# Router products of the normalised rows, made in the mix stage and not in the first layer norm

### Which function is being tuned?

```python
xn = layernorm(x)                                    # 6250 rows of 256
x = x + gnn(xn, src, dst, edge_weight) + mix(xn)     # gnn: scatter-add over 100000 edges, two products
xt = layernorm(x)
logits = xt @ Wr + br                                # Wr: 256 x 8
top_p, top_idx = top_k(softmax(logits), 2)           # two of 8 experts for each row
...                                                  # expert products, weighted sum, added to x
def mix(x):
    ...                                              # keys and values, normalised, folded into w1
    h = gelu(ret @ w1 + b1)
    return h @ w2 + b2 + x
```

### What was edited?

The 98 narrow products (two for each tile) leave the loop of the first layer norm. They are made in the mix stage instead, right behind the second mix product of the same tile, into eight more columns of its bank, from the turned tile that the mix stage has in its ring. VectorE scales them into `XL` tile by tile, and adds the parts with the means and the constant once after the last tile. The ring's next load now waits for those products too and is issued two steps later. The router's part of `Wm2` (four transposes of 128 columns, then narrow products) is made beside key steps 12 and 16, and not at the start of the edge stage.

```diff
         def keys_tensor(e):
-            ... (transposes of Wm2 and the router's column products, in the first steps)
+            yield
+            yield
+            yield
+            added = columns_steps(e)
...
+                if i in COLUMNS_AT:          # (12, 16)
+                    next(added)
                 yield
@@ mix_tensor, down(t)
-                e.matmul(bank[6 + t % 2][:, 0:DE], ones_b, b2_b, start=False, stop=True).then_inc(s_mfp, 1)
+                e.matmul(bank[6 + t % 2][:, 0:DE], ones_b, b2_b, start=False, stop=True)
+                for q in range(KC):
+                    k = e.matmul(bank[6 + t % 2][:, DE:DE + NX], xnT_ring[:, c % 2, q, j * P:(j + 1) * P], Wr[:, q, :],
+                                 start=(q == 0), stop=(q == KC - 1))
+                k.then_inc(s_mfp, 1)
@@ tensor_edges, first layer norm
-            def router_rows(t):
-                e.wait_ge(s_xnT, t + 1)
-                for q in range(KC):
-                    k = e.matmul(bank[1][:, t * NX:(t + 1) * NX], xnT[:, q, t * P:(t + 1) * P], Wr[:, q, :],
-                                 start=(q == 0), stop=(q == KC - 1))
-                k.then_inc(s_rx, 1)
-
             for t in range(NT):
-                if t == CT:
-                    e.wait_ge(s_cols, 6)
-                    e.wait_ge(s_w, WEIGHTS)
-                if t >= CT:
-                    router_rows(t - CT)
                 e.wait_ge(s_xn, t + 1)
...
-            for t in range(NT - CT, NT):
-                router_rows(t)
@@ keys_vector
-                if i == 0:
-                    ... (router part of Wm2, wsum, means)
-                if i == 1:
-                    e.wait_ge(s_rx, NT)
-                    ... (XL = (ve + 1) * products of all tiles, + means)
-                if i == 2:
-                    ... (XL += constant)
+                if i == COLUMNS_AT[1] + 1:
+                    e.wait_ge(s_rp, 2)
+                    ... (router part of Wm2, wsum, bsum, one_more = ve + 1)
@@ mix_vector
                         e.wait_ge(s_mfp, t + 1)
-                        e.tensor_tensor(XE[:, t, :], XE[:, t, :], bank[6 + t % 2][:, 0:DE], ALU.add).then_inc(s_mfin, 1)
+                        ps = bank[6 + t % 2]
+                        vec.done(e.tensor_scalar(XL[:, t, :], ps[:, DE:DE + NX], one_more[:, t:t + 1], None, ALU.mult))
+                        vec.wait()
+                        e.tensor_tensor(XE[:, t, :], XE[:, t, :], ps[:, 0:DE], ALU.add).then_inc(s_mfin, 1)
+            ... (means, XL += means, XL += bsum, .then_inc(s_rv, 1))
@@ mix_scalar, load(c)
                 if c >= 2:
                     e.wait_ge(s_mh, KC * (c - 1))
+                    e.wait_ge(s_mfp, 4 * (c - 1))
@@ product_scalar
             e.wait_ge(s_mh, KC * NCH)
+            e.wait_ge(s_rv, KC + 3)
```

More of the change, by code:

```diff
@@ L175, in gps_layer @@
         shift = small(NT)
-        WORK = 12660
+        one_more = small(NT)
+        WORK = 12668
         third = region("third", NT * D, late)
@@ L216, in gps_layer @@
         wsum = work(NX)
-        tmp_at = KC * (3 * D + D + DE + P + D + DE) + 2 * D + D + 4 * HD + 2 * KC * NX + NX
+        bsum = work(NX)
+        tmp_at = KC * (3 * D + D + DE + P + D + DE) + 2 * D + D + 4 * HD + 2 * KC * NX + 2 * NX
         xn_ring = work(2, CT, D)
@@ L282, in gps_layer @@
         s_ham = sem("ham")
-        s_rx, s_rp, s_rv = sem("rx"), sem("rp"), sem("rv")
+        s_rp, s_rv = sem("rp"), sem("rv")
         s_xnTd, s_xr = sem("xnTd"), [sem(f"xr{i}") for i in range(2)]
@@ L398, in gps_layer, with columns_steps @@
         q_full = E // QE
-        RX_SUM = NT * NX
-        def keys_tensor(e):
+        def columns_steps(e):
             e.wait_ge(s_w, WEIGHTS)
-            e.wait_ge(s_xnT, NT)
+            e.wait_ge(s_cols, 6)
             for j in range(KC):
                 for q in range(KC):
-                    k = e.transpose(bank[5][:, j * D + q * P:j * D + (q + 1) * P], Wm2[:, q, j * P:(j + 1) * P], ident)
+                    k = e.transpose(bank[1][:, j * D + q * P:j * D + (q + 1) * P], Wm2[:, q, j * P:(j + 1) * P], ident)
             k.then_inc(s_rp, 1)
-            yield
             yield
@@ L415, in keys_tensor @@
                 for j in range(KC):
-                    e.matmul(bank[1][:, RX_SUM + (2 + q) * NX:RX_SUM + (3 + q) * NX], kvs[:, j, q * P:(q + 1) * P], Wr[:, j, :],
+                    e.matmul(bank[0][:, (2 + q) * NX:(3 + q) * NX], kvs[:, j, q * P:(q + 1) * P], Wr[:, j, :],
                              start=(j == 0), stop=(j == KC - 1))
@@ L419, in keys_tensor @@
                 for q in range(KC):
-                    k = e.matmul(bank[1][:, RX_SUM + i * NX:RX_SUM + (i + 1) * NX], ones[:, :], rows[:, q, :],
-                                 start=(q == 0), stop=(q == KC - 1))
+                    k = e.matmul(bank[0][:, i * NX:(i + 1) * NX], ones[:, :], rows[:, q, :], start=(q == 0), stop=(q == KC - 1))
             k.then_inc(s_rp, 1)
             yield
+        COLUMNS_AT = (12, 16)
+        def keys_tensor(e):
+            yield
+            yield
+            yield
+            added = columns_steps(e)
             def kv_add(t):
@@ L568, in tensor_edges @@
                 k.then_inc(s_colp, 1)
-            def router_rows(t):
-                e.wait_ge(s_xnT, t + 1)
-                for q in range(KC):
-                    k = e.matmul(bank[1][:, t * NX:(t + 1) * NX], xnT[:, q, t * P:(t + 1) * P], Wr[:, q, :],
-                                 start=(q == 0), stop=(q == KC - 1))
-                k.then_inc(s_rx, 1)
-            for t in range(NT):
-                if t == CT:
-                    e.wait_ge(s_cols, 6)
-                    e.wait_ge(s_w, WEIGHTS)
-                if t >= CT:
-                    router_rows(t - CT)
+            for t in range(NT):
                 e.wait_ge(s_xn, t + 1)
@@ L642, in keys_vector @@
             centre(heads(Wkv[:, 0, :]))
-            for q in range(KC):
-                e.tensor_scalar(Wrb[:, q, :], Wr[:, q, :], cols[:, 4, q:q + 1], None, ALU.mult).then_inc(s_rv, 1)
             yield
@@ L647, in keys_vector @@
             centre(heads(bkv))
-            e.wait_ge(s_rp, 1)
-            e.tensor_copy(kvs.rearrange("p a b -> p (a b)"), bank[5][:, :]).then_inc(s_rv, 1)
             yield
@@ L671, in keys_vector @@
             yield
-            by_tile = lambda v: v.unsqueeze(2).broadcast_to((P, NT, NX))
-            to_tiles = lambda v: v.unsqueeze(1).broadcast_to((P, NT, NX))
-            means = kvs.rearrange("p a b -> p (a b)")[:, 0:NT * NX].rearrange("p (a b) -> p a b", b=NX)
             for i in range(NT + 4):
-                if i == 0:
-                    e.wait_ge(s_rp, 2)
[L679 to L683, removed]
-                if i == 1:
-                    e.wait_ge(s_rx, NT)
[L686 to L691, removed]
-                if i == 2:
-                    vec.done(e.tensor_tensor(XL, XL, to_tiles(bank[1][:, RX_SUM + NX:RX_SUM + 2 * NX]), ALU.add))
+                if i == COLUMNS_AT[0] - 1:
+                    for q in range(KC):
+                        e.tensor_scalar(Wrb[:, q, :], Wr[:, q, :], cols[:, 4, q:q + 1], None, ALU.mult).then_inc(s_rv, 1)
+                if i == COLUMNS_AT[0] + 1:
+                    e.wait_ge(s_rp, 1)
+                    e.tensor_copy(kvs.rearrange("p a b -> p (a b)"), bank[1][:, :]).then_inc(s_rv, 1)
+                if i == COLUMNS_AT[1] + 1:
+                    e.wait_ge(s_rp, 2)
+                    e.tensor_copy(Wm2[:, :, D:DE], bank[0][:, 2 * NX:4 * NX].rearrange("p (a b) -> p a b", b=NX)).then_inc(s_rv, 1)
+                    vec.done(e.tensor_copy(wsum, bank[0][:, 0:NX]))
+                    vec.done(e.tensor_copy(bsum, bank[0][:, NX:2 * NX]))
+                    vec.done(e.tensor_scalar(one_more, ve, 1.0, None, ALU.add))
                     vec.wait()
@@ L773, in mix_vector @@
                         e.wait_ge(s_mfp, t + 1)
-                        e.tensor_tensor(XE[:, t, :], XE[:, t, :], bank[6 + t % 2][:, 0:DE], ALU.add).then_inc(s_mfin, 1)
+                        ps = bank[6 + t % 2]
+                        vec.done(e.tensor_scalar(XL[:, t, :], ps[:, DE:DE + NX], one_more[:, t:t + 1], None, ALU.mult))
+                        vec.wait()
+                        e.tensor_tensor(XE[:, t, :], XE[:, t, :], ps[:, 0:DE], ALU.add).then_inc(s_mfin, 1)
+            by_tile = lambda v: v.unsqueeze(2).broadcast_to((P, NT, NX))
+            to_tiles = lambda v: v.unsqueeze(1).broadcast_to((P, NT, NX))
+            means = kvs.rearrange("p a b -> p (a b)")[:, 0:NT * NX].rearrange("p (a b) -> p a b", b=NX)
+            vec.done(e.tensor_tensor(means, by_tile(mv[:, :, 0]), to_tiles(wsum), ALU.mult))
+            vec.wait()
+            vec.done(e.tensor_tensor(XL, XL, means, ALU.add))
+            vec.wait()
+            e.tensor_tensor(XL, XL, to_tiles(bsum), ALU.add).then_inc(s_rv, 1)
         def dense_vector(e):
@@ L1041, in mix_scalar @@
             for c in range(NCH):
-                if c + 2 < NCH:
```

(8 more changed lines are left out.)

### Where does the old version spend its time?

How to read it: one execution, slowest core, us unless ns; L and a number is a source line. 1 busy time by engine, 2 the same in 40 slices (tenths; PEclk the granted TensorE clock), 3 DMA queues, 4 the chain that set the end, 5 groups by cost and what they waited for, 6 DMA issues and landing times. The chain is left out here.

```text
span 2155.4 us, 36218 instructions
## 1 busy us (share of the span) xinstructions
PE 1799.6 (83%) x10577; PEld 1514.4 (70%) x10577; DVE 1576.7 (73%) x5163; ACT 1119.2 (52%) x2255; POOL 1231.5 (57%) x799
## 2 busy tenths in 40 slices
PE   3989898687878888887988728826999999999999
PEld 3956666466666665656766514613999999999998
DVE  5666576787787877784433129798888989988897
ACT  2544454222224242423322202848898989998997
POOL 1457788687777878887777840001444444454443
PEclk7599999798889998998999859965999999999999
DMA  9868877677778787878888777352787878878785
GB/s 316 297 150 152 151 107 102 99 125 106 111 111 168 112 173 115 174 102 186 160 165 150 115 159 244 103 194 80 215 235 223 246 228 234 247 229 231 230 242 148
DMA packets 324271, 373.54 MB, mean 173 GB/s; under 512 B 36518, under 2 KB 284025, under 8 KB 324063
## 3 DMA queue, kind: packets, MB, share of 16 engines
q1 hardware_dynamic: 193660, 235.27, 35.7%
q0 software_dynamic: 101664, 101.02, 34.9%
q10 hardware_dynamic: 28738, 34.82, 5.2%
HBM read 225.25 MB, written 146.72 MB: 173 GB/s over the span
## 5 line engine op out<-in xcount | busy, mean ns | idle before, releaser
L1216 POOL DMA_INDIRECT acc_dram<-third x566 | 902.9, 1595 | 270.0 <-issue 142.0
L2179 POOL DMA_INDIRECT out<-node,small x105 | 176.9, 1685 | 334.8 <-DVE node L2109 245.3
L608 PE MATMUL bank<-work,third 128*128 128x256 f32 x1132 | 310.4, 418 | 41.0 <-ACT third L1170 40.9
L2032 PE MATMUL bank<-up_parts 128*128 128x256 f32 (+1 forms) x2688 | 331.7, 283 | 3.4 <-DVE up_parts L2063 3.4
L2032 PEld LDWEIGHTS bank<-up_parts 128*128 128x128 f32 x2688 | 326.3, 193 | 5.0 <-DVE up_parts L2063 5.0
L2045 PE MATMUL bank<-down_parts 128*128 128x256 f32 x2520 | 315.4, 284 | 0.0
L1170 ACT ACTIVATE third<-bank 128x512 f32<-128x512 f32 x283 | 168.1, 597 | 266.2 <-DMA acc_dram<-third 199.2
L2045 PEld LDWEIGHTS bank<-down_parts 128*128 128x128 f32 x2520 | 305.3, 191 | 0.0
L608 PEld LDWEIGHTS bank<-work,third 128*128 128x128 f32 x1132 | 227.0, 213 | 82.4 <-ACT third L1170 40.6
L1160 ACT ACTIVATE third<-bank 128x512 f32<-128x512 f32 (+1 forms) x142 | 84.7, 597 | 354.7 <-PE bank L597 350.1
L526 PE MATMUL bank<-turned 128*128 128x245 f32 (+2 forms) x432 | 145.9, 440 | 86.3 <-DVE turned L864 84.0
(11 more groups left out here) (307 smaller groups left out, 2919.9 us busy)
## 6 DMA issues: line engine op xcount, KB each, us to landing
turned<-in_w_up SPq DMA_DIRECT2D x56, 1024.0 KB, 5.3
turned<-in_w_down SPq DMA_DIRECT2D x56, 1024.0 KB
acc_dram<-fixed SPq DMA_DIRECT2D x15, 1280.0 KB, 10.2
work<-xn_dram SPq DMA_DIRECT2D x146, 128.0 KB, 3.2
work<-acc_dram SPq DMA_DIRECT2D x72, 256.0 KB, 4.5
work<-src_dram SPq DMA_DIRECT2D x141, 128.0 KB, 4.0
at_dram<-turned ACTq DMA_DIRECT2D x48, 256.0 KB, 4.0
work<-at_dram ACTq DMA_DIRECT2D x24, 512.0 KB, 4.7
```

The lines of the kernel that those rows point to most:

```text
L608: k = e.matmul(bank[3 + h][:, (u - t) * D:(u - t + 1) * D], B[:, u % (2 * QUAD), :], win[:, q % 3, :], start=True, stop=True)
L1216: e.indirect_dma_start(acc_dram[i], bass.IndirectOffsetOnAxis(put_i[:, t:t + 1], 0), M[:, t % (ROW_QUADS * QUAD), :], None, compute_op=ALU ...
L2032: k = e.matmul(ps, W1s[:, 2 * b + wp, q, h * P:(h + 1) * P], xTs[:, 2 * b + xp, q, 0:w], start=(q == 0 and (wp, xp) == TERMS[0]), stop=(q ...
L2179: e.indirect_dma_start(out, bass.IndirectOffsetOnAxis(slot_i[:, n:n + 1], 0), yb[:, i % 2, c, :], None, bounds_check=N - 1, oob_is_err=Fal ...
```

### How long did it take before?

| | |
|---|---|
| median of 3 runs | 2150.36 us (2147.8 to 2155.89) |
| profiled execution, its own time | 2156.68 us |
| its span | 2155.4 us |
| mean granted TensorE clock | 0.898 |
| TensorE busy | 1799.6 us (83%) |
| VectorE busy | 1576.7 us (73%) |
| ScalarE busy | 1119.2 us (52%) |
| GpSimd busy | 1231.5 us (57%) |

### Did it help?

Slower: a run takes 0.64% more time than it did.

The changed kernel takes 2164.7 us (median of 20 runs, 2160.34 to 2173.85) against 2153.47 us before (median of 20 runs, 2141.61 to 2161.35). The ratio is 1.0064, with a 95% interval of 1.005 to 1.0078: slower by 0.6%, where 2141 us was forecast.

What follows compares the result with a forecast made beforehand. The prediction took GpSimd's scatters to set the edge stage's pace, so an earlier start passes to the end: 2150 - 9 (earlier windows) - 2 (router column products) + 2 (late scatters) = 2141 us, between 2128 and 2153.

Steps and rivals of the forecast that it cites:

- The early start: Edge stage: starts about 9 us earlier, plus perhaps 2 us from router column products gone from its start; passes to the end.
- What would hold the start back: Before the edge stage: of 19 us gained, only about 9 count, as first scatters' windows lie behind transfers at 356 GB/s.
- The cost in the mix stage: Mix stage: 196 narrow products, 23 us of TensorE spread over gaps, plus short VectorE instructions; 2 us charged for late scatters.
- The strongest way to the other side: Edge stage: scatters wait oftener for in-order TensorE; 23 us and VectorE's waits land nearly whole, about 2162 us; slower given 0.12.
- GpSimd sets the pace: Edge stage: scatters on GpSimd, 902.9 us busy and 270.0 idle, 142 of it plain issue, set the pace.
- the starting point: Whole kernel: the time before the change, taken as 2150 us, from which the forecast's terms were counted.

### Why was the prediction wrong?

The main cause: the work moved into the mix stage, 196 narrow products on TensorE and 49 scalings on VectorE, lengthens the edge stage by about 21 us, and the early start brings only about 10 us. With both left out the kernel took 2145.75 us, 9.5 us less than the kernel before in the same comparison; with both it takes 11.2 us more.

- **The early start: about right.** The prediction said the edge stage would start about 11 us earlier, and that this would pass to the end. The first scatter started at 92.3 us in place of 105.9, 13.6 us earlier, and 9.5 us were left at the end when nothing was added elsewhere.
- **What would hold the start back: the mechanism held, its terms were off.** The prediction counted only 9 us of a gain of 19 us in the layer norm, because the windows from HBM come behind the transfers. TensorE's first edge product did start 18.9 us earlier (79.74 us in place of 98.60), while the first window was asked for only 9.6 us earlier (86.6 us in place of 96.2), and TensorE's first sum waited for it until 88.81 us. Before, the first sum had stood behind other products until 103.33 us, so more than the 9.6 us came through. But the prediction took 356 GB/s as the most that the transfers could do, and 0.84 us of ScalarE for a tile. The transfers reached 393 GB/s, and ScalarE became the pace at 0.76 us for a tile (one tile's normalising starts at 75.57 us, the next at 76.33), so that the 9 came out so near is partly luck. On the rate, the Trainium skill ("Perfetto Trace Analysis", Engine Utilization, Roofline) calls 358 GB/s a core's share and about 120% of it the practical ceiling of a single core; this trace agrees, 393 is 110%.
- **The cost in the mix stage: the step that failed.** The prediction charged 2 us for "scatters that come late" through the added work, because TensorE "has gaps" there and GpSimd's idle time is more than half plain issue. The cost was about 21 us. The added work itself was sized about right for TensorE (23 us said, 20 us measured); VectorE's 13 us were named and not sized. The error is the reading of the gaps. TensorE's idle time in that stage was not free time: 84.0 us of it before the change were waits for VectorE's dense sums, while VectorE waited 83.5 us for TensorE's products. With the added work these waits were no shorter, 87.8 and 92.3 us, and the stage was longer. Each engine waits for the other, so a delay of either can come back to it; this fits the waits and was not isolated. Doubling showed how little room there was: the second set of products cost 27 us where the first, without the scaling, cost 7; the second scaling cost 9 us where the first, without the products, cost nothing.
- **The strongest way to the other side: near in number, half right in its mechanism.** The prediction gave it about 2162 us, if the scatters wait for TensorE's one stream and the 23 us and VectorE's waits land nearly whole; 2164.7 us was measured. But nothing landed whole: the 33 us of both engines cost 21, and TensorE's 20 us without VectorE's scaling cost 7. That the number is so near is in part luck.
- **GpSimd sets the pace: true on average, and misleading.** 566 scatters of 1.6 us and their issue fill most of the stage, but a late sum or index delays them, and little makes it up. The 161st scatter started 15.8 us earlier than before the change, the 449th 8.1 us later and the last 6.1 us later. Between the 161st and the 449th the waits for copied sums grew from 14.8 to 27.5 us and those for indices from 2.7 to 15.0 us.

Of the 24 us by which the forecast missed, about 19 are the cost in the mix stage. Some 3 are the starting point, as 2150 us was the median of three runs and 20 runs gave 2153.47, and the rest is the early start.

The later ring loads and the router columns moved to the key steps are not the main cause: they are all in the kernel that took 2145.75 us, and TensorE waited 0.2 us in all for the ring.

### What carries over to other kernels?

Before work is moved into a stage because an engine is idle there a sixth of the time, read what ends that idle time: where two engines wait for each other, the idle time of both is not room for as much work. Here 13 us more on VectorE alone cost nothing, 20 us more on TensorE alone cost 7, and the 33 us of both cost 21, while each of the two engines had waited 84 us for the other. Look for the place of a start and an end that can be compared event by event: here the starts of the same 566 scatters in both traces showed where a lead of 16 us was won and where it was lost.

### What did the hardware show that was not expected?

VectorE's selections stand still while GpSimd adds. The timeline of GpSimd in the changed kernel, its last two adds of the first layer norm:

```profile
73.88 4.11 POOL L1204 TENSOR_TENSOR node<-node,work 128x1792 f32<-128x1792 f32 x1 [1.61 <-ACT work L1145]
79.28 4.02 POOL L1204 TENSOR_TENSOR node<-node,work 128x1792 f32<-128x1792 f32 x1 [1.29 <-ACT work L1145]
```

And VectorE's in the same stretch:

```profile
74.07 4.78 DVE L955 TENSOR_SCALAR third<-fixed,third 128x128 f32<-128x128 f32 x4
...
79.40 4.05 DVE L960 SCALAR_TENSOR_TENSOR third<-third,fixed 128x128 bf16<-128x128 f32 x1
...
83.99 1.10 DVE L955 TENSOR_SCALAR third<-fixed,third 128x128 f32<-128x128 f32 x4
```

L955 and L960 are VectorE's work on the selections. Four selections (L955) take 4.78 us beside the add, and four more take 1.10 us once the adds are over; one product (L960), of 0.28 us elsewhere, takes 4.05 us beside the add, ending 0.15 us after the add ends. The Trainium skill ("SBUF — State Buffer", SBUF: two separate sides) describes the port pair that VectorE and GpSimd share as an exclusive lock, held for a whole instruction; this trace agrees. It was not tried here what these adds cost the start of the edge stage. TensorE waited 3.49 us for the selection at 83.99 us, but its first sum also waited for a window from HBM until 88.81 us.

TensorE's granted clock stayed at 0.50 from 40 to 80 us although the narrow products were gone and its busy time fell from 16.02 to 11.16 us in the first of the two stretches, and from 20.00 to 17.39 us in the second: that is the lower of its two levels, 1.2 GHz, with either mixture of work.
